# Two key blocks ahead of the output products in a cross-attention kernel

## The chip, the cores and the metric

The kernel runs on one core of one Trainium2 chip. The metric is device time in microseconds (us) of one execution, as the median of several runs.

## The reference

The layer takes 2 sequences of 256 tokens with 512 features, `x`, and a context of 4096 tokens with 256 features for each. It computes, in float32, with a layer norm ahead of each part:

```python
x = x + cross_attention(norm(x), ctx)   # 16 query heads, 8 key/value heads, head size 128
x = x + self_attention(norm(x))         # 16 heads of 32, causal, with a distance decay
x = x + mixture_of_experts(norm(x))     # 8 experts, 2 a token, and a shared expert
# cross attention: q = x @ Wq; k = ctx @ Wk; v = ctx @ Wv; each k, v head serves two q heads
# out = softmax(q k^T / sqrt(128)) v, and then out @ Wo
```

Only the cross attention is touched by the change.

## The kernel before

Every float32 product is made of three products of split operands: each operand is a high part (rounded) and a low part (the remainder), and low x high, high x low and high x high are summed in PSUM. ScalarE copies the high part out, VectorE (for some operands GpSimd) subtracts it to make the low part, so almost every operand passes two engines before TensorE may use it.

The cross attention (`cross`) goes over 2 batches of 8 key/value heads. A step of the work, `group`, is one head: it scores head `u+1` and, beside that, applies the probabilities of head `u`, and it adds the output of head `u-1` to `X`. Its parts, by name and by line:

- `keys_make` (L942): 6 matmuls make a key block of 512 context tokens; there are SB = 8 in a head. ScalarE copies the high part (`keys_high`, L597), VectorE makes the low one (`keys_low`, L742).
- `score` (L950): 3 matmuls make the scores of 128 query rows (4 such tiles `t`, two heads by two row tiles) against a key block; VectorE adds the mask, writes them to SBUF and keeps their maximum (`scores_out`, L746). After the last block `maxima` (L753) makes the row maxima, on which ScalarE's exponentials (`exp_piece`, L568) depend.
- `turn` (L961): 4 transposes turn 128 columns of the probabilities, a chunk; 32 in a head. ScalarE copies the high part (`pt_high`, L584), VectorE makes the low one (`pt_low`, L734). A turn that begins a piece of exponentials waits for all four of that piece; piece 0 covers block 0, and piece 1, which `exp_ahead` takes between the copies of the first four chunks, covers block 1 and so chunks 4 to 7.
- `pv` (L970): 3 matmuls apply a turned chunk to the values, two chunks behind the turn. The values' high parts are ScalarE's (`values_high`), their low parts GpSimd's.
- `project` (L910): the output products, 3 matmuls for each of 4 row tiles. They need the high and low part of the attention output (`output_high` L618 on ScalarE, `output_low` L774 on VectorE); `residual` (L765) adds them to `X` on VectorE.
- `query_high` and `query_low` (L606, L778) split the query of the next head; the first score of a group waits for it.

Key blocks, output products and scores share a ring of 4 PSUM banks (`RING`). Each use has a place number in the group, given by `k_at`, `o_at` and `s_at`; `free` lets TensorE write a place when VectorE has read the place 4 before it. So the order of the places, TensorE's order and VectorE's order have to agree, and the order on every engine is written out by hand. Engines run their instructions in that order, and wait on semaphores.

In a group with output products (`op`) and values (`pv`), that is 6 in each batch, TensorE's order at the start is: key block 0, the four output products, turn 0, turn 1, key block 1, turn 2, value product 0, turn 3, key block 2, value product 1, turn 4, the first score. ScalarE: an exponential, the output's high part, an exponential, key block 0, two exponentials, and then for each of the first four chunks the copy and an exponential of piece 1, with key blocks 1 and 2 behind chunks 1 and 3 (`KEYS_BESIDE`) and the query behind that. The first two groups of a batch differ: one only scores, and one has no output products; both make three key blocks in front. Around the batch boundary (`first_part` for the second batch) and in the last group, the output products stand two by two behind turns 0 and 1.

Of the kernel before, what the change touches and what calls it, by code (L numbers as in the profile page):

```python
# [235 lines left out]
def cross(nc, ctx_in, mask, wk, wv, wo, q_dram, v_dram, attn_w, X, ident, prob):  # L236
# [12 lines left out]
    KEYS_BESIDE = (1, 3)  # L249
# [25 lines left out]
    def k_at(n, op):  # L275
        if n < 3:
            return n + (QT if op and n else 0)
        return 7 + NC + 5 * (n - 3) - (0 if op else QT)

    def o_at(t):  # L280
        return 1 + t
# [18 lines left out]
    with ExitStack() as ctx:  # L300
# [266 lines left out]
        def _(act):  # L567
# [91 lines left out]
            def group(u, R, op, pv, last=False):  # L659
# [5 lines left out]
                elif op:  # L665
                    exp_piece(u, 0, 0)
                    output_high(u - 1)
                    exp_piece(u, 0, 1)
                    keys_high(R, 0, op)
                    for t in range(2, QT):  # L670
                        exp_piece(u, 0, t)
                else:
                    for n in range(3):
                        exp_piece(u, 0, n)
                        keys_high(R, n, op)
                    exp_piece(u, 0, 3)
                for n in range(SB):
                    if n == 2 and pv:
                        output_weight_high(u, R + (o_at(QT - 1) + 1) if op else R)
                    for q in range(NC):  # L680
                        if pv:
                            pt_high(u, n * NC + q)
                            exp_ahead(u, n, q)
                            if n == 0 and op and q in KEYS_BESIDE:
                                keys_high(R, KEYS_BESIDE.index(q) + 1, op)
                            if n == 0 and q == NC - 1:
                                query_high(u + 1, R)
                            if q == NC - 1:
# [36 lines left out]
        def _(v):  # L725
# [87 lines left out]
            def first_part(b):  # L813
                u = b * HKV - 1
                R = first_base(b)
                for n in range(SB + V_LAG):
                    if b and n == 0:
                        output_low(u - 1)
                    if n == (2 if b else 0):
                        values_weight_low(b, 0)  # L820
                    if n == (6 if b else 3):
                        values_weight_low(b, 1)
                    for q in range(NC):
                        if b and n < SB:
                            pt_low(u, n * NC + q)
                        if b and n == 0 and q < 2:
                            for t in range(2 * q, 2 * q + 2):
                                residual(b - 1, R, t, t, u - 1)
# [16 lines left out]
            def group(b, u, R, op, pv):  # L845
# [4 lines left out]
                keys_low(b, R, u + 1, 0, op)  # L850
# [3 lines left out]
                if not (op and pv):  # L854
                    for n in range(1, 3):
                        keys_low(b, R, u + 1, n, op)
                for n in range(SB):
                    for t in range(NC):
                        if pv:
                            pt_low(u, n * NC + t)  # L860
                            if n == 0 and op and t in KEYS_BESIDE:
                                keys_low(b, R, u + 1, KEYS_BESIDE.index(t) + 1, op)
                            if n == 0 and t == NC - 1:
                                query_low(b, u + 1)
                            if n >= 1:
# [25 lines left out]
            output_low(u - 1)  # L891
            for k in range(SCH):
                if k < 2:
                    for t in range(2 * k, 2 * k + 2):
# [1137 lines left out]
```

## Time and profile before

| | |
|---|---|
| median of 3 runs | 2131.12 us |
| lowest and highest run | 2127.91 and 2131.88 us |
| the profiled execution's own time | 2130.71 us |
| its span, first to last instruction | 2129.0 us |
| granted TensorE clock, mean over the span | 0.984 |
| TensorE matmuls busy | 2014.4 us, 95% |
| VectorE busy | 1203.2 us, 57% |
| ScalarE busy | 990.7 us, 47% |
| GpSimd busy | 293.2 us, 14% |

The busy share counts a matmul from its start to its modelled end, and matmuls overlap; a stretch with a high share can still hold short stalls, and these are found in the timeline, where a row's bracket gives the idle time of the engine ahead of it and what ended it. The share is also an average over stages with different limits: the cross attention fills the first 1500 us or so, the self-attention and the experts the rest.

### The profile page before, as it was taken

To read this page: it belongs to the slowest core of one execution; us is meant where nothing else is said; L and a number is where in the kernel's file an instruction comes from. 1 tells how busy PE (TensorE), PEld (TensorE's weight loads), DVE (VectorE), ACT (ScalarE), POOL (GpSimd) and SP (SyncE) were. 2 spreads that over 40 slices of the span, in tenths; PEclk is the share of its full clock that TensorE was granted. 3 is DMA by queue.
4 is the path that set the end of the run, shared out by engine and by line. 5 is a ranking of instruction groups with operands and counts; after the bars stand their busy time and mean duration, and the time that the engine had idled before them with its cause. 6 is when DMAs were issued, how large, how long until landed. Compare 5 with 4: busy or idle time off the path is not lost. (4 is left out here: it accounts for less than half of the span.)

```text
span 2129.0 us, 33049 instructions
## 1 busy us (share of the span) xinstructions
PE 2014.4 (95%) x10596; PEld 1662.4 (78%) x10596; DVE 1203.2 (57%) x2668; ACT 990.7 (47%) x2093; POOL 293.2 (14%) x234
## 2 busy tenths in 40 slices
PE   7899999999999999999999999998787999999998
PEld 6787777877887778877887787786653779999997
DVE  3457667666667655766667666675676440222113
ACT  3202665676576661166676566657254431111111
POOL 0200111211211112011211121112233000000000
PEclk9899999999999999999999999999899999999998
DMA  7452111111111145311111111112102326544440
GB/s 218 165 187 71 35 43 42 47 30 46 42 34 34 60 149 188 124 33 48 43 30 47 37 34 47 35 44 89 30 0 97 152 106 232 197 188 160 160 161 20
DMA packets 121888, 186.64 MB, mean 88 GB/s; under 512 B 11896, under 2 KB 69424, under 8 KB 117712
## 3 DMA queue, kind: packets, MB, share of 16 engines
q1 hardware_dynamic: 119136, 181.06, 25.4%
q10 hardware_dynamic: 2672, 4.55, 0.6%
q8 instruction: 47, 0.77, 0.1%
q14 instruction: 33, 0.27, 0.0%
HBM read 146.78 MB, written 38.80 MB: 87 GB/s over the span
## 5 line engine op out<-in xcount | busy, mean ns | idle before, releaser
L740 DVE TENSOR_TENSOR crs_ptl<-crs_tp,crs_pth 128x512 fp32r<-128x512 f32 x512 | 353.0, 690 | 221.4 <-ACT crs_pth L588 221.1
L588 ACT ACTIVATE crs_pth<-crs_tp 128x512 fp32r<-128x512 f32 x504 | 300.8, 597 | 290.8 <-PE crs_tp L967 287.7
L509 POOL TENSOR_TENSOR crs_vl<-crs_vraw,crs_vh 128x512 fp32r<-128x512 f32 x128 | 165.7, 1295 | 1115.4 <-ACT crs_vh L595 1115.4
L958 PE MATMUL crs_ring<-crs_kh,crs_ql 128*128 128x512 f32 x512 | 234.2, 457 | 16.0 <-DVE crs_ql L780 16.0
L967 PE MATMUL crs_tp<-all_ident,crs_prob 128*128 128x128 f32 x1024 | 198.3, 275 | 21.1 <-ACT crs_more L574 21.1
L967 PEld LDWEIGHTS crs_tp<-all_ident,crs_prob 128*128 128x128 f32 x1024 | 139.9, 140 | 97.8 <-ACT crs_more L574 37.6
L977 PE MATMUL crs_ov<-crs_ptl,crs_vh 128*128 128x512 f32 x512 | 208.3, 407 | 2.0 <-DVE crs_ptl L740 1.5
L977 PE MATMUL crs_ov<-crs_pth,crs_vh 128*128 128x512 f32 x512 | 202.6, 396 | 0.0
L958 PE MATMUL crs_ring<-crs_kh,crs_qh 128*128 128x512 f32 x512 | 201.8, 394 | 0.0
L958 PE MATMUL crs_ring<-crs_kl,crs_qh 128*128 128x512 f32 x512 | 201.1, 393 | 0.0
L977 PE MATMUL crs_ov<-crs_pth,crs_vl 128*128 128x512 f32 x512 | 200.5, 392 | 0.0
L967 PE MATMUL crs_tp<-all_ident,crs_more 128*128 128x128 f32 x1024 | 196.7, 274 | 0.0
L574 ACT ACTIVATE crs_prob<-crs_prob,crs_nmax 128x512 f32<-128x512 f32 (+1 forms) x192 | 165.6, 863 | 65.3 <-DVE crs_nmax L755 65.3
L750 DVE CUSTOM_DVE_ANT_0 crs_prob<-crs_ring,crs_maskb 128x512 f32<-128x512 f32 x256 | 172.7, 683 | 4.8 <-PE crs_ring L958 4.7
L750 DVE CUSTOM_DVE_ANT_0 crs_more<-crs_ring,crs_maskb 128x512 f32<-128x512 f32 x256 | 172.6, 682 | 0.0
L1785 ACT ACTIVATE ex_hT<-moe_bank,moe_b_cols 128x160 f32<-128x160 f32 x128 | 43.4, 390 | 266.1 <-PE moe_bank L1941 266.1
L574 ACT ACTIVATE crs_more<-crs_more,crs_nmax 128x512 f32<-128x512 f32 (+1 forms) x192 | 165.8, 864 | 0.0
L744 DVE TENSOR_TENSOR crs_kl<-crs_ring,crs_kh 128x512 fp32r<-128x512 f32 x128 | 88.5, 692 | 132.9 <-ACT crs_kh L599 132.9
L1941 PE MATMUL moe_bank<-moe_bufT,moe_w 128*128 128x160 f32 x1024 | 146.8, 301 | 0.6 <-ACT moe_bufT L1780 0.6
L1941 PEld LDWEIGHTS moe_bank<-moe_bufT,moe_w 128*128 128x128 f32 x1024 | 141.2, 190 | 5.3 <-issue 2.6
L967 PEld LDWEIGHTS crs_tp<-all_ident,crs_more 128*128 128x128 f32 x1024 | 128.4, 141 | 0.0
L799 DVE COPY crs_more<-crs_ring 128x512 f32<-128x512 f32 x128 | 88.1, 691 | 69.4 <-PE crs_ring L939 47.6
(265 smaller groups left out, 3535.9 us busy)
## 6 DMA issues: line engine op xcount, KB each, us to landing
moe_w<-in_L_ffn_w SPq DMA_DIRECT2D x48, 1024.0 KB, 11.6
v_scratch<-crs_more SPq DMA_DIRECT2D x64, 512.0 KB, 2.9
crs_vraw<-v_scratch SPq DMA_DIRECT2D x128, 256.0 KB, 2.7
ex_w<-in_L_ffn_w SPq DMA_DIRECT2D x16, 1024.0 KB, 12.0
crs_prob<-in_ctx SPq DMA_DIRECT2D x32, 256.0 KB, 3.8
crs_wo<-in_L_xattn_Wo SPq DMA_DIRECT2D x16, 512.0 KB, 4.3
moe_w<-in_L_ffn_sw SPq DMA_DIRECT2D x8, 1024.0 KB, 13.1
qry_wq<-in_L_xattn_Wq SPq DMA_DIRECT2D x16, 256.0 KB, 4.3
```

The lines of the kernel that those rows point to most:

```text
L509: nc.gpsimd.tensor_tensor(vl[:, n % VR, :, :], vraw[:, :, :], vh[:, n % VR, :, :].bitcast(F32), ALU.subtract).then_inc(s["v_lo"], 1)
L574: act.activation(w, w, ACT.Exp, bias=nmax[:, t:t + 1], accum_out=rs[:, t, PIECE_OF[n]:PIECE_OF[n] + 1]).then_inc(s["p_ready"], 1)
L588: act.activation(pth[:, k % PT, :], tp[k % PT][:, :], ACT.Copy).then_inc(s["pt_hi"], 1)
L740: v.tensor_tensor(ptl[:, k % PT, :], tp[k % PT][:, :], pth[:, k % PT, :].bitcast(F32), ALU.subtract).then_inc(s["pt_lo"], 1)
L744: v.tensor_tensor(kl[:, n % KR, :], ring[k_at(n, op) % RING][:, :], kh[:, n % KR, :].bitcast(F32), ALU.subtract).then_inc(s["ring_free"], 1)
L750: v.tensor_tensor_reduce(probs(t, n * BANK, (n + 1) * BANK), ring[at % RING][:, :], maskb[:, n * BANK:(n + 1) * BANK], op0=ALU.add, op1=AL ...
L799: v.tensor_copy(v_out(i), ring[at % RING][:, :].rearrange("p (j n) -> p j n", j=4)).then_inc(s["ring_free"], 1)
L958: m = pe.matmul(ring[at % RING][:, :], a[:, t // RT, rows], w[:, n % KR, :], start=i == 0, stop=i == 2)
L967: m = pe.transpose(tp[k % PT][:, t * P:(t + 1) * P], probs(t, k * P, (k + 1) * P), ident[:, :])
L977: m = pe.matmul(ov[:, :], a[:, k // NC % VR, k % NC, :], w[:, k % PT, :], start=k == 0 and i == 0, stop=k == SCH - 1 and i == 2)
L1785: m = act.activation(hT[:, 2 * n + q, :], h_ps[n % 2][:, q * SL:(q + 1) * SL], ACT.Gelu, bias=b1_cols[:, bass.ds(e * FC + (2 * n + q), 1)])
L1941: m = pe.matmul(h_ps[n % 2][:, q * SL:(q + 1) * SL], w1[i][:, c, fc * P:(fc + 1) * P], bufT[:, i, c, :], start=c == 0, stop=c == KC - 1)
```

## The change

In a steady group the second key block is made ahead of the output products too (`AHEAD = 2`), the output products move one place back, and the third key block stands behind turn 1 (`KEYS_BESIDE = 1`), where the query's two parts stand as well now, two chunks sooner than before. ScalarE copies key block 1 ahead of the last exponential of piece 0. A group without output products has two key blocks in front instead of three, and the third behind turn 1. At the start of the second batch and in the last group all four output products and their residuals stand ahead of turn 0. The number and kind of instructions stay the same.

```diff
--- before.py
+++ after.py
@@ -246,7 +246,8 @@
     PT = 3
     LAG = 2
 
-    KEYS_BESIDE = (1, 3)
+    AHEAD = 2
+    KEYS_BESIDE = 1
     QUADS = 2
     VST = 2
 
@@ -274,11 +275,11 @@
 
     def k_at(n, op):
         if n < 3:
-            return n + (QT if op and n else 0)
+            return n + (QT if op and n >= AHEAD else 0)
         return 7 + NC + 5 * (n - 3) - (0 if op else QT)
 
     def o_at(t):
-        return 1 + t
+        return AHEAD + t
 
     def s_at(n, t, op):
         return 7 + NC * n + min(n, SB - 3) + t - (0 if op else QT)
@@ -665,14 +666,15 @@
                 elif op:
                     exp_piece(u, 0, 0)
                     output_high(u - 1)
-                    exp_piece(u, 0, 1)
-                    keys_high(R, 0, op)
-                    for t in range(2, QT):
-                        exp_piece(u, 0, t)
+                    for n in range(AHEAD):
+                        exp_piece(u, 0, 1 + n)
+                        keys_high(R, n, op)
+                    exp_piece(u, 0, 3)
                 else:
-                    for n in range(3):
+                    for n in range(AHEAD):
                         exp_piece(u, 0, n)
                         keys_high(R, n, op)
+                    exp_piece(u, 0, 2)
                     exp_piece(u, 0, 3)
                 for n in range(SB):
                     if n == 2 and pv:
@@ -681,10 +683,9 @@
                         if pv:
                             pt_high(u, n * NC + q)
                             exp_ahead(u, n, q)
-                            if n == 0 and op and q in KEYS_BESIDE:
-                                keys_high(R, KEYS_BESIDE.index(q) + 1, op)
-                            if n == 0 and q == NC - 1:
+                            if n == 0 and q == KEYS_BESIDE:
                                 query_high(u + 1, R)
+                                keys_high(R, 2, op)
                             if q == NC - 1:
                                 if n < SB - 1:
                                     values_high(u, n + 1)
@@ -816,6 +817,8 @@
                 for n in range(SB + V_LAG):
                     if b and n == 0:
                         output_low(u - 1)
+                        for t in range(QT):
+                            residual(b - 1, R, t, t, u - 1)
                     if n == (2 if b else 0):
                         values_weight_low(b, 0)
                     if n == (6 if b else 3):
@@ -823,9 +826,6 @@
                     for q in range(NC):
                         if b and n < SB:
                             pt_low(u, n * NC + q)
-                        if b and n == 0 and q < 2:
-                            for t in range(2 * q, 2 * q + 2):
-                                residual(b - 1, R, t, t, u - 1)
                         if n >= V_LAG:
                             values_out(b, (n - V_LAG) * NC + q, v_at(n - V_LAG, q))
                         if q == 1 and CTX_LAG <= n < SB + CTX_LAG:
@@ -847,21 +847,20 @@
                     query_low(b, u + 1)
                 if op and pv:
                     output_low(u - 1)
-                keys_low(b, R, u + 1, 0, op)
+                for n in range(AHEAD):
+                    keys_low(b, R, u + 1, n, op)
                 if op:
                     for t in range(QT):
                         residual(b if pv else b - 1, R, o_at(t), t, u - 1 if pv else u)
-                if not (op and pv):
-                    for n in range(1, 3):
-                        keys_low(b, R, u + 1, n, op)
+                if not pv:
+                    keys_low(b, R, u + 1, 2, op)
                 for n in range(SB):
                     for t in range(NC):
                         if pv:
                             pt_low(u, n * NC + t)
-                            if n == 0 and op and t in KEYS_BESIDE:
-                                keys_low(b, R, u + 1, KEYS_BESIDE.index(t) + 1, op)
-                            if n == 0 and t == NC - 1:
+                            if n == 0 and t == KEYS_BESIDE:
                                 query_low(b, u + 1)
+                                keys_low(b, R, u + 1, 2, op)
                             if n >= 1:
                                 scores_out(R, n - 1, t, op)
                         else:
@@ -889,10 +888,9 @@
                     group(b, g + (u0 - 1), ring_base(b, g), True, True)
             u = G - 1
             output_low(u - 1)
+            for t in range(QT):
+                residual(B - 1, LAST - 2 * QT, t, t, u - 1)
             for k in range(SCH):
-                if k < 2:
-                    for t in range(2 * k, 2 * k + 2):
-                        residual(B - 1, LAST - 2 * QT, t, t, u - 1)
                 if high_on_vector(k):
                     pt_split(u, k)
                 else:
@@ -979,15 +977,14 @@
 
             def first_part(b):
                 u = b * HKV - 1
+                if b:
+                    for t in range(QT):
+                        project(first_base(b), t, t, u - 1)
                 for n in range(SB + V_LAG):
                     for q in range(NC):
                         k = n * NC + q
                         if b and n < SB:
                             turn(u, k)
-                        if b and n == 0 and q < 2:
-
-                            for t in range(2 * q, 2 * q + 2):
-                                project(first_base(b), t, t, u - 1)
                         if n >= V_LAG:
                             values_make(b, (n - V_LAG) * NC + q, 0, v_at(n - V_LAG, q))
                         if b and LAG <= k < SCH + LAG:
@@ -1000,20 +997,20 @@
 
             def group(b, u, R, op, pv_too):
                 pe.wait_ge(s["w_lo"], wk_count(u + 1))
-                keys_make(R, 0, op)
+                for n in range(AHEAD):
+                    keys_make(R, n, op)
                 if op:
                     for t in range(QT):
                         project(R, o_at(t), t, u - 1 if pv_too else u)
-                if not (op and pv_too):
-                    for n in range(1, 3):
-                        keys_make(R, n, op)
+                if not pv_too:
+                    keys_make(R, 2, op)
                 for n in range(SB):
                     for t in range(NC):
                         k = n * NC + t
                         if pv_too:
                             turn(u, k)
-                            if n == 0 and op and t in KEYS_BESIDE:
-                                keys_make(R, KEYS_BESIDE.index(t) + 1, op)
+                            if n == 0 and t == KEYS_BESIDE:
+                                keys_make(R, 2, op)
                             if n == 1 and t == 0:
                                 pe.wait_ge(s["q_lo"], q_count(b, u + 1))
                             if n >= 1:
@@ -1042,12 +1039,11 @@
                 with pe.Fori(2, HKV) as g:
                     group(b, g + (u0 - 1), ring_base(b, g), True, True)
             u = G - 1
+            for t in range(QT):
+                project(LAST - 2 * QT, t, t, u - 1)
             for k in range(SCH + LAG):
                 if k < SCH:
                     turn(u, k)
-                if k < 2:
-                    for t in range(2 * k, 2 * k + 2):
-                        project(LAST - 2 * QT, t, t, u - 1)
                 if k >= LAG:
                     pv(u, k - LAG)
             for t in range(QT):
```

## Rows read from the trace of the kernel before

**Rows 1.** Busy time by stretch, six steady groups; length, then engines, granted clock, DMA share, GB/s:
```profile
...
278.55:729.30 450.75, 438.46 (x2282) 358.17 (x2281) 309.47 (x684) 293.50 (x599) 79.84 (x59) 1.00 0.14 39
...
```

**Rows 2.** Waits: engine, line, releaser: us in total, times, longest:
```profile
...
PE crs_ring L958 <- DVE crs_ql L780: 16.0, 14, 1.2
...
PE crs_ring L916 <- DVE crs_ptl L776: 11.3, 13, 1.4
...
```

**Rows 3.** Timeline of TensorE, a steady group's start: start, us, what [idle before]:
```profile
...
429.02 0.62 PE L947 MATMUL crs_ring<-crs_ctxh,crs_wl 128*128 128x512 f32 x2
...
429.48 0.61 PE L947 MATMUL crs_ring<-crs_ctxl,crs_wh 128*128 128x512 f32 x2
...
431.38 0.49 PE L916 MATMUL crs_ring<-crs_woh,crs_ptl 128*128 128x512 f32 x1 [0.84 <-DVE crs_ptl L776]
...
434.24 0.38 PE L967 MATMUL crs_tp<-all_ident,crs_prob 128*128 128x128 f32 x2
...
435.03 0.71 PE L947 MATMUL crs_ring<-crs_ctxh,crs_wl 128*128 128x512 f32 x2
...
436.49 0.38 PE L967 MATMUL crs_tp<-all_ident,crs_prob 128*128 128x128 f32 x2
...
440.27 0.44 PE L967 MATMUL crs_tp<-all_ident,crs_prob 128*128 128x128 f32 x2
...
442.16 0.49 PE L958 MATMUL crs_ring<-crs_kh,crs_ql 128*128 128x512 f32 x1 [1.23 <-DVE crs_ql L780]
...
```

**Rows 4.** Timeline of ScalarE, the same stretch:
```profile
...
431.04 0.58 ACT L599 ACTIVATE crs_kh<-crs_ring 128x512 fp32r<-128x512 f32 x1
...
434.87 0.60 ACT L588 ACTIVATE crs_pth<-crs_tp 128x512 fp32r<-128x512 f32 x1 [1.84 <-PE crs_tp L967]
...
440.01 0.21 ACT L574 ACTIVATION_READ_ACCUMULATOR crs_more<-crs_more,crs_nmax 128x1 f32 x1
...
440.58 0.65 ACT L610 ACTIVATE crs_qh<-crs_qf 128x512 fp32r<-128x512 f32 x1
...
```

**Rows 5.** Timeline of VectorE, the same stretch:
```profile
...
430.47 0.69 DVE L776 TENSOR_TENSOR crs_ptl<-crs_ov,crs_pth 128x512 fp32r<-128x512 f32 x1 [1.45 <-ACT crs_pth L620]
...
431.65 0.69 DVE L744 TENSOR_TENSOR crs_kl<-crs_ring,crs_kh 128x512 fp32r<-128x512 f32 x1 [0.49 <-ACT crs_kh L599]
...
432.38 2.81 DVE L772 SCALAR_TENSOR_TENSOR all_X<-crs_ring,crs_rinv,all_X 128x512 f32<-128x512 f32 x4
...
```

**Rows 6.** Timeline of TensorE, second batch's group without output products:
```profile
...
922.52 0.44 PE L967 MATMUL crs_tp<-all_ident,crs_prob 128*128 128x128 f32 x2 [1.39 <-ACT crs_more L574]
...
923.76 0.50 PE L958 MATMUL crs_ring<-crs_kh,crs_ql 128*128 128x512 f32 x1 [0.59 <-DVE crs_ql L780]
...
```

**Rows 7.** Timelines of VectorE and TensorE, second batch's start and last group:
```profile
...
730.32 0.69 DVE L776 TENSOR_TENSOR crs_ptl<-crs_ov,crs_pth 128x512 fp32r<-128x512 f32 x1 [0.83 <-ACT crs_pth L620]
...
733.15 0.44 PE L967 MATMUL crs_tp<-all_ident,crs_prob 128*128 128x128 f32 x2 [3.50 <-ACT crs_more L574]
...
740.03 0.44 PE L967 MATMUL crs_tp<-all_ident,crs_prob 128*128 128x128 f32 x2 [0.75 <-ACT crs_more L574]
...
1440.25 0.44 PE L967 MATMUL crs_tp<-all_ident,crs_prob 128*128 128x128 f32 x2 [3.50 <-ACT crs_more L574]
...
1448.24 0.44 PE L967 MATMUL crs_tp<-all_ident,crs_prob 128*128 128x128 f32 x2
...
```

**Rows 8.** Busy time by stretch, columns as in rows 1:
```profile
...
203.74:278.55 74.81, 70.81 (x363) 57.61 (x363) 48.27 (x109) 48.45 (x99) 13.35 (x10) 0.98 0.14 41
...
912.26:985.48 73.22, 69.21 (x363) 56.41 (x363) 48.18 (x109) 48.46 (x99) 13.36 (x10) 1.00 0.14 42
...
1441.40:1444.80 3.40, 3.40 (x11) 2.72 (x10) 2.10 (x3) 1.81 (x5) 0.00 (x0) 0.50 0.02 5
...
1458.50:1460.80 2.30, 0.12 (x2) 0.01 (x1) 1.98 (x3) 2.30 (x5) 0.00 (x0) 1.00 0.00 0
...
1462.00:1465.30 3.30, 3.30 (x13) 2.83 (x12) 1.38 (x2) 1.81 (x4) 0.63 (x1) 0.50 0.27 79
...
```

## The prediction

> **What bounds the kernel now.** I read the table by stretch first. Between 278.55 and 729.30 us six equal cross-attention groups run, and TensorE is busy 438.46 of 450.75 us at a granted clock of 1.00 [rows 1]; the second batch repeats these six after 985.48. So in twelve of the sixteen groups the time is TensorE's instruction stream plus its stalls, 75.1 us a group. The list of waits says where the stalls are: the scores wait for the low part of the query, 16.0 us in 14 waits, and the output products for the low part of the attention output, 11.3 us in 13 [rows 2]. Then I followed one group boundary on TensorE [rows 3], ScalarE [rows 4] and VectorE [rows 5]; all twelve boundaries show the same two stalls. At 431.38 the output products start after 0.84 us of idling for VectorE's remainder; at 442.16 the first score starts after 1.23 us for the query's low part [rows 3]. In between ScalarE is the tight engine: from 434.87 to 440.22 it copies four turned chunks, takes four exponentials (the second piece, which the fifth turn needs) and copies one key block, without a gap [rows 4].
>
> **The change, part by part: a steady group (twelve).** Times are those of the boundary at 429.02.
>
> TensorE. A key block is six matmuls, 0.46 per two [rows 3], so 1.38. Two in front end at 429.02 + 2.76 = 431.78, just after the remainder lets the products go at 431.38: the first stall is filled. The four products took 2.86 (431.38 to 434.24), so the first turn comes at about 434.6 instead of 434.24, or 0.04 less if a product stream that did not stall saves its restart.
>
> The bank. The fourth product now takes the bank of key block 1, and waits for VectorE's remainder of it. That remainder is one exponential and one copy behind the one of block 0. ScalarE's run of 5.33 holds four such pairs, one key copy and the last accumulator read: (5.33 - 0.48 - 0.1) / 4 = 1.19 a pair [rows 4]. So it runs from 431.65 + 1.19 = 432.84 to 433.53; with the 0.22 that the products took to answer VectorE (430.47 + 0.69 to 431.38) it frees the bank at 433.75. The fourth product is due at 431.78 + 2.14 = 433.92. It is not delayed, with 0.17 to spare; each tenth beyond that costs 1.2 us over twelve groups.
>
> VectorE. Four residual updates stand behind that remainder: they begin at about 433.45 instead of 432.38 [rows 5], take 2.81, and the low part of chunk 0 follows until 436.95. The first value product needs it at 434.6 + 0.79 (two turns) + 1.46 (key block 2) + 0.36 (a turn) = 437.2 [rows 3]. It is hidden by that key block; without the block it would be 1.4 us late, which would come out of the stall below.
>
> ScalarE. The copy of block 1 goes ahead of the fourth exponential, where ScalarE was waiting anyway (idle 1.84 before 434.87), so nothing there. Then the old run of 5.33, from the first chunk's copy to the end of the last accumulator read, loses the copy of block 1, gains that of block 2, which stood behind it, and gains the query's copy. That is 0.65 long, and with the 0.12 by which neighbours overlap here, 0.53. It starts 0.63 after the first turn as before: 434.6 + 0.63 + 5.33 + 0.53 = 441.09.
>
> What waits last. The fifth turn follows the last accumulator read by 0.05 (440.22 to 440.27) and takes 0.40; the query's low part is long done by then, so the score follows at 441.09 + 0.05 + 0.40 = 441.54 instead of 442.16. A group gains **0.6 us**, not the whole of both stalls: they become one, before the fifth turn, waiting for ScalarE. Its length: the stream from the first to the fifth turn, 6.03, less the key block that left, 1.46, ends at 434.6 + 4.57 = 439.17; the turn comes at 441.14, so about 2.0 us of idling. Behind the score TensorE is the bound again, so the 0.6 is kept. Twelve groups: 12 x 0.61 = 7.3. Bounds: nothing, if the run on ScalarE or the bank is later than worked out; 2.4 a group if both stalls went.
>
> SyncE's next query load stands behind the third value load and goes out as before; no transfer is added. GpSimd follows the value copies, which move by under 0.2.
>
> **The two groups without output products** (from 203.74 and 912.26). The third key copy leaves the front, and 0.48 sooner the first turn, but it comes back in the chunks, and the query's copy with it; so the last exponential, and with it the fifth turn at 922.52, comes 0.53 later. The score used to follow that turn by 1.24 [rows 6], and follows now by 0.40. Gain 1.24 - 0.53 - 0.40 = 0.3 each, 0.6 in all.
>
> The two groups that only score: in the first batch the order stays; in the second TensorE has no stall there, and the same blocks stand in another order. Nothing.
>
> **The ends.** At the start of the second batch TensorE idles 3.50 us before the first turn, and the products then stand between the turns [rows 7]. In front, they start 0.91 after VectorE's remainder, as in the steady groups, at 730.32 + 0.91 = 731.23, and end at 734.09: the turn moves from 733.15 to 734.09. But ScalarE's copies no longer wait for turns behind products: 734.09 + 0.65 + 4.85 (its run without a key copy) + 0.05 gives the fifth turn at 739.64 instead of 740.03: 0.4. In the last group the same stall precedes 1440.25, so the products start at 1438.33 and end at 1441.19; with one copy of 0.49 taken by VectorE the fifth turn comes at 1441.19 + 0.65 + 4.36 + 0.05 = 1446.25 instead of 1448.24: 2.0, about half of it because the clock fell to 0.50 there at 1441.40 [rows 8]. Both ends are ScalarE's afterwards, so the gain is kept. Bounds: 0 and 2.9 each, the length of the products.
>
> **The clock.** It shows two levels, 1.00 (2.4 GHz) and 0.50 (1.2 GHz). The stalls of 1.23 never lowered it in the six groups [rows 1]. It fell at 1441.40, after the stall of 3.50; from 1458.50 to 1460.80 TensorE did almost nothing, and at 1462.00 the clock was 0.50 [rows 8]. The new stall of 2.0 lies between 1.23 and 2.3. A fall has a clean price, and the same stalls don't always bring one: the two groups without output products are equal in instructions, one had a mean clock of 0.98 and one of 1.00, and they take 74.81 and 73.22 us [rows 8]: 1.59. In that pair no single stall was above 1.5; the last two, 1.39 and 0.59, stand 0.7 apart [rows 6], and together they are as long as the new one. So a fall in some of the twelve is well possible; I take no more than before in the likeliest case, as 2.0 is below the single stalls that preceded a fall, and one pair of stalls in two did not lower it.
> The Trainium skill (TensorE: Matmul & The Clock Gate, "A second HAM failure mode: psum-queue depth-cycling") tells of a kernel in which short idling between matmul groups made the clock go back and forth, with throughput lost each time. The trace has not shown that for the stalls of up to 1.23; by the rule the new stall would do it in every group, and the sum would be 10.3 less 12 x 1.59, a loss of 8.8.
>
> **Sum.** 7.3 + 0.6 + 0.4 + 2.0 = 10.3 us off 2130.71, the profiled execution's own time: 2120.4. The median of the runs is 0.41 above that execution, so **2121 us**.
>
> **The rivals.**
> *The clock falls in some groups.* For it: the new stall is one of 2.0 where there were 0.84 and 1.23. Against: the single stalls that preceded a fall were 2.3 and more. Three to eight falls at 1.59: 2125.6 to 2133.5. Chance 0.25, about a third of that still faster by over 0.2%.
> *It falls in nearly every group* (the other side): same place, same price; from ten falls on it decides, 2120.8 + 15.9 = 2136.7, twelve give 2139.9. For it speaks the rule cited; against it that the same stalls lowered it in one of two equal groups only. Chance 0.08.
> *The stall only moves.* The wait for block 1's bank has 0.17 to spare and ScalarE's run was worked out without a gap; if the one is missed by 0.4 and the other has 0.3 of waits, the 0.6 is gone and only the ends and odd groups count, 2128, or 2131 if they don't either. Chance 0.13.
> *It goes later still:* the copy of key block 2 stands on ScalarE ahead of the third chunk. It is asked for about 1.2 us after TensorE ended that block; were the block later by 2 us, since its bank needs the first residual update, each group would lose 0.8, 10 us in all: 2131 to 2141. Chance 0.04.
> *As forecast*, with no more than two falls: 2117 to 2125. Chance 0.5.
>
> **Chances and range.** About 0.2% (4.3 us) is what a measurement of this kernel can tell from no change. Faster: 0.5 + 0.08 = 0.58. Same: the rest of the middle falls, 0.17, and most of the moved stall, 0.29 in all. Slower: 0.08 + 0.04, and 0.01 from the moved stall, 0.13. The range reaches from 2116 (forecast, and one old fall of 1.6 not coming back, with 0.1 a group more) to 2132, which leaves out the many falls; the likeliest case alone has 2117 to 2125.
>
> **What would show it.** Right: six groups take about 446 to 447 instead of 450.75; the list of waits has no score waiting for the query and no product for the output's remainder in the steady groups, and instead turns wait for ScalarE's exponentials, about 2 us, twelve times; granted clock 1.00 there. Wrong: a granted clock under 1.00 in these stretches, the fourth product waiting for a key block's remainder, or ScalarE waiting between the first chunk's copy and the last exponential.

## The result and the profile after

| | before | changed |
|---|---|---|
| median of the runs compared | 2131.93 us (14 runs) | 2125.73 us (14 runs, 2122.18 to 2128.7) |
| ratio, 95% interval | | 0.9975 (0.9967 to 0.9983) |
| profiled execution, its span | 2130.71, 2129.0 us | 2128.06, 2126.3 us |
| mean granted clock | 0.984 | 0.981 |

The change makes the kernel faster: the medians differ by 6.2 us, the ratio says 0.25% or 5.3 us. That is inside the range given, but only about half of the 10 us forecast.

The list of waits of the changed kernel (engine, line, releaser: us in total, times, longest) shows the stalls exchanged as foreseen. The scores' wait for the query, 16.0 us in [rows 2], is gone, and the products' wait, 11.3 us there, has shrunk to 4.2. In their place turns wait longer for ScalarE's exponentials, 39.7 us in 23 waits where there were 21.1 in 12; each of the twelve steady groups now has one such wait of about 1.87.

```profile
PE crs_tp L965 <- ACT crs_more L575: 39.7, 23, 3.6
...
PE crs_ring L914 <- DVE crs_ptl L777: 4.2, 3, 1.4
```

Before, the first of these two read:

```profile
PE crs_tp L967 <- ACT crs_more L574: 21.1, 12, 3.6
```

The boundary that answers to [rows 3] begins 0.67 us sooner in this trace, at 428.35 instead of 429.02. TensorE there (start, us, what, idle before):

```profile
428.35 0.61 PE L945 MATMUL crs_ring<-crs_ctxh,crs_wl 128*128 128x512 f32 x2
...
431.07 0.39 PE L914 MATMUL crs_ring<-crs_woh,crs_ptl 128*128 128x512 f32 x1
...
433.80 0.38 PE L965 MATMUL crs_tp<-all_ident,crs_prob 128*128 128x128 f32 x2
...
440.36 0.44 PE L965 MATMUL crs_tp<-all_ident,crs_prob 128*128 128x128 f32 x2 [1.86 <-ACT crs_more L575]
...
440.77 0.47 PE L956 MATMUL crs_ring<-crs_kh,crs_ql 128*128 128x512 f32 x1
```

ScalarE in the same stretch: the run that the fifth turn waits for, from the first chunk's copy over the query's copy to the last accumulator read.

```profile
434.44 0.60 ACT L589 ACTIVATE crs_pth<-crs_tp 128x512 fp32r<-128x512 f32 x1 [1.59 <-PE crs_tp L965]
...
436.82 0.62 ACT L611 ACTIVATE crs_qh<-crs_qf 128x512 fp32r<-128x512 f32 x1
...
440.09 0.22 ACT L575 ACTIVATION_READ_ACCUMULATOR crs_more<-crs_more,crs_nmax 128x1 f32 x1
```

The products follow the key blocks without a stall, and one stall of 1.86 is left before the fifth turn. So the local mechanism is the forecast one. The table by stretch (length, busy time of the five engines, granted clock, DMA share, GB/s) shows what it was worth: three steady groups one by one, both batches of six, the two groups without output products, the start of the second batch and the end of the stage.

```profile
277.63:352.12 74.49, 72.62 (x382) 59.79 (x382) 51.22 (x115) 49.09 (x100) 13.37 (x10) 1.00 0.15 42
352.12:428.17 76.05, 74.18 (x382) 60.96 (x381) 51.30 (x115) 49.09 (x100) 13.36 (x10) 0.98 0.14 40
428.17:502.56 74.39, 72.53 (x382) 59.75 (x381) 51.21 (x115) 49.09 (x100) 13.36 (x10) 1.00 0.14 41
277.63:727.37 449.74, 438.53 (x2282) 360.89 (x2281) 307.46 (x684) 294.32 (x599) 79.50 (x59) 0.99 0.14 39
982.99:1434.28 451.29, 440.07 (x2282) 362.06 (x2281) 307.54 (x684) 294.32 (x599) 79.45 (x59) 0.99 0.14 39
...
204.73:277.63 72.90, 68.68 (x363) 56.30 (x363) 47.90 (x109) 48.61 (x99) 13.38 (x10) 1.00 0.14 42
909.56:982.99 73.43, 70.26 (x363) 57.62 (x363) 47.99 (x109) 48.72 (x99) 13.37 (x10) 0.98 0.14 42
...
1434.28:1489.73 55.45, 46.35 (x251) 36.17 (x249) 34.54 (x54) 38.98 (x83) 11.42 (x9) 0.97 0.27 86
...
727.37:909.56 182.19, 173.59 (x847) 143.25 (x846) 115.97 (x211) 60.34 (x120) 28.66 (x15) 0.99 0.45 144
```

The last two stretches stood as follows before the change:

```profile
729.30:912.26 182.96, 173.10 (x847) 143.24 (x846) 115.47 (x211) 60.40 (x120) 28.62 (x15) 0.99 0.44 143
1436.40:1493.87 57.47, 47.57 (x251) 37.21 (x249) 34.42 (x54) 39.53 (x83) 11.43 (x9) 0.94 0.25 83
```

Seven of the twelve steady groups take 74.4 us at a granted clock of 1.00; five take 76.0 at 0.98. Before, all twelve took 75.13 (450.75 / 6) at 1.00 [rows 1]. The two kinds have the same instructions. What differs is seen on TensorE behind the stall, here in a group of the second kind:

```profile
589.18 0.44 PE L965 MATMUL crs_tp<-all_ident,crs_prob 128*128 128x128 f32 x2 [1.88 <-ACT crs_more L575]
...
589.98 0.63 PE L956 MATMUL crs_ring<-crs_kl,crs_qh 128*128 128x512 f32 x1
590.40 0.63 PE L956 MATMUL crs_ring<-crs_kh,crs_qh 128*128 128x512 f32 x1
...
593.32 0.39 PE L956 MATMUL crs_ring<-crs_kl,crs_qh 128*128 128x512 f32 x1
593.55 0.40 PE L956 MATMUL crs_ring<-crs_kh,crs_qh 128*128 128x512 f32 x1
```

Here the turn after the stall still runs at full speed. Then the same score matmul that takes 0.39 at 593.32 takes 0.63, and one starts every 0.42 instead of every 0.23. After some 3.2 us the speed is back. In the second steady group such a stretch stands by itself in the table:

```profile
364.70:367.90 3.20, 3.20 (x11) 2.51 (x10) 1.39 (x3) 1.39 (x4) 1.27 (x1) 0.50 0.14 32
```

The clock is at 1.2 GHz there (0.50), with TensorE busy throughout. Half of 3.2 us is the 1.6 us by which the two kinds of group differ. I call this a fall below, and a group without one undisturbed.

**The account of the two profiled executions**, from these rows and those of before:

| stretch | before to changed, us |
|---|---|
| twelve steady groups | 901.67 to 901.03: -0.6, made of 12 x -0.73 = -8.8 and 5 x 1.6 = +8.0 |
| two groups without output products | 74.81 + 73.22 to 72.90 + 73.43: -1.7 |
| start of the second batch | 182.96 to 182.19: -0.8 |
| last group, up to self-attention | 57.47 to 55.45: -2.0 |
| start of the kernel | 203.74 to 204.73: +1.0 |
| everything after cross-attention | 635.1 to 636.6: +1.4 |

They add up to the 2.65 us between 2130.71 and 2128.06. The change touches neither of the last two stretches, and over the kernels of this study the start lies between 202.2 and 205.6 and the rest between 631.8 and 636.6, so those 2.4 us are spread. The changed kernel's profiled execution is 2.3 above its own median.

### The profile page after: what moved, and what is told of

It is laid out like the page before. It is cut to its first block and busy times, and to the rows that moved or that the text cites. A ratio compares the mean times of both kernels' runs of the same rounds, so it can differ in the third digit from the quotient of the medians.

```text
span 2126.3 us, 33049 instructions
## 1 busy us (share of the span) xinstructions
PE 2015.3 (95%) x10596; PEld 1668.3 (78%) x10596; DVE 1199.1 (56%) x2668; ACT 992.1 (47%) x2093; POOL 292.5 (14%) x234
## 5 line engine op out<-in xcount | busy, mean ns | idle before, releaser
L965 PE MATMUL crs_tp<-all_ident,crs_prob 128*128 128x128 f32 x1024 | 198.8, 276 | 39.7 <-ACT crs_more L575 39.7
```

Of the source, the lines that this page charges most:

```text
L965: m = pe.transpose(tp[k % PT][:, t * P:(t + 1) * P], probs(t, k * P, (k + 1) * P), ident[:, :])
```

## Experiments

The theory: the local gain is real, and the falls behind the new stall give most of it back. The rival: the gain is lost in the order of the work itself, and the clock is only a symptom. In all kernels the twelve steady groups are the place to look. A stall is quoted by the idle time that the trace puts before the turn; the falls are counted over the twelve groups.

**Filling the stall.** The changed kernel, with six more matmuls ahead of the fifth turn. They write the bank that this turn then writes anew, and wait for that bank, as the turn does, but not for ScalarE's exponential.

```diff
                         if pv_too:
+                            if k == NC:
+                                pe.wait_ge(s["pt_lo"], u * SCH + (k - PT + 1))
+                                for i in range(6):
+                                    pe.matmul(tp[k % PT][:, :], wh[:, i % CC, :], ctxh[:, i % CC, 0:BANK], start=True, stop=True)
                             turn(u, k)
```


> The changed kernel, with six matmuls more (1.4 us at the full clock) ahead of the fifth turn of every group that applies probabilities; they write a bank that this turn writes anew, and use operands long in place, so they only fill the stall of 2.0 us there. Theory 1 (five of twelve groups run 1.6 us longer because the granted clock falls after that stall): no group longer than 74.6 us, granted clock 1.00 in all twelve, and about 8 us less than the changed kernel: 2117 to 2119. Theory 2 (the longer groups have another cause, such as the time at which loads land, and the clock only goes along): groups of 76.0 us stay, 2125 to 2127. Theory 3 (the stall is partly TensorE's own answer time and six matmuls lengthen it): every group longer, over 2128.

Measured: 2118.54 us, 0.9935 (0.9922 to 0.9949) of before; no fall. By stretch, the two batches of six; then TensorE at the fifth turn:

```profile
277.53:724.35 446.82, 443.83 (x2318) 365.23 (x2317) 307.32 (x685) 294.15 (x599) 79.57 (x59) 1.00 0.14 40
980.46:1426.95 446.49, 443.54 (x2318) 365.22 (x2317) 307.36 (x684) 294.13 (x599) 79.52 (x59) 1.00 0.14 40
```

```profile
436.70 1.54 PE L1014 MATMUL crs_tp<-crs_ctxh,crs_wh 128*128 128x512 f32 x6
438.75 0.44 PE L965 MATMUL crs_tp<-all_ident,crs_prob 128*128 128x128 f32 x2 [0.51 <-ACT crs_more L575]
```

Work that computes nothing makes the twelve groups 7.7 us shorter (901.03 to 893.31) and the kernel 7.2 faster than the changed one. The turn still waits for ScalarE, and the groups keep the length of an undisturbed one, 74.4. So what was lost is the clock, and the order of the work costs nothing. The same with two matmuls instead of six:

> The changed kernel with two filler matmuls (0.46 us) ahead of the fifth turn in place of six: the same order and, where the clock stays, the same 74.4 us a group, with a stall of 1.6 instead of 2.0. Theory 1 (what lowers the clock is the length of the single stall, and 1.5 is short enough, as where key block 2 is copied late): no fall in the twelve groups, 2116 to 2120. Rival (it is the group's period of 74.4 against the chip's own timing, whatever the stall): falls in about five groups, 2124 to 2127.

Measured: 2115.88 us, 0.9928 (0.9913 to 0.9943); no fall; stall 1.42. The first six groups, then the turn:

```profile
278.26:724.94 446.68, 438.25 (x2294) 360.77 (x2293) 307.29 (x685) 294.12 (x599) 79.56 (x59) 1.00 0.12 40
```

```profile
439.44 0.44 PE L965 MATMUL crs_tp<-all_ident,crs_prob 128*128 128x128 f32 x2 [1.42 <-ACT crs_more L575]
```

Shortening the stall by 0.44 is enough; the length of the group is again that of an undisturbed one.

**The query alone.** The kernel before, with only the query's split moved behind the second chunk (VectorE's part likewise):

```diff
+                            if n == 0 and q == 1:
+                                query_high(u + 1, R)
                             if n == 0 and op and q in KEYS_BESIDE:
                                 keys_high(R, KEYS_BESIDE.index(q) + 1, op)
-                            if n == 0 and q == NC - 1:
-                                query_high(u + 1, R)
```


> The kernel before, with one part of the change alone: the query is split behind the second chunk instead of the fourth, ahead of key block 1; nothing else moves. Theory 1 (ScalarE's run up to the last exponential of the second piece sets the fifth turn; the query is the only thing the score waits for): that run is 0.53 longer, the fifth turn comes at 440.80 in the times of the boundary shown, the score at 441.21 instead of 442.16, 0.95 less a group, and the stalls are 0.84 and 0.66, so that the clock stays at 1.00: twelve groups of 74.2 us, 11.4 us plus 0.6 for the two groups without output products, 2119 to 2121. Rival (the key block in front is what gains, by filling the first stall): the query alone brings 0.2 or less a group, 2129 to 2132.

Measured: 2121.48 us, 0.995 (0.9936 to 0.9963), half a microsecond above what was expected; no fall. TensorE's two stalls at the boundary, and the first six groups:

```profile
428.20 0.49 PE L916 MATMUL crs_ring<-crs_woh,crs_ptl 128*128 128x512 f32 x1 [0.84 <-DVE crs_ptl L776]
...
437.61 0.44 PE L967 MATMUL crs_tp<-all_ident,crs_prob 128*128 128x128 f32 x2 [0.50 <-ACT crs_more L574]
```

```profile
277.30:722.25 444.95, 437.12 (x2282) 358.03 (x2281) 308.93 (x684) 293.51 (x599) 79.47 (x59) 1.00 0.14 40
```

A group takes 74.17 us, 0.96 less than before: more than the whole change gives an undisturbed group. The stalls stay two and short, 0.84 and 0.50.

**The key blocks alone.** The changed kernel, with the query's split back behind the fourth chunk (VectorE's part likewise):

```diff
                             if n == 0 and q == KEYS_BESIDE:
-                                query_high(u + 1, R)
                                 keys_high(R, 2, op)
+                            if n == 0 and q == NC - 1:
+                                query_high(u + 1, R)
```


> The changed kernel with the query's two copies back behind the fourth chunk, so that key block 1 in front and the ends are what is left of the change. Theory 1: the fifth turn comes at 440.61 in the times of the boundary shown and the score, which waits for the query again, at 441.97 instead of 442.16: a group gains 0.2 where the clock stays, in two stalls of 1.4 and 0.9 close together, which lower it in some groups: 2124 to 2134, and the gain of the change in a steady group is the query's. Rival (the key block in front is the larger part): groups of 74.4 to 74.6 without a fall.

Measured: 2128.16 us, 0.9987 (0.9978 to 0.9996), which holds the gain of the ends; two falls. An undisturbed group, one with a fall, and the boundary's stalls:

```profile
352.34:427.17 74.83, 72.81 (x382) 59.77 (x381) 51.39 (x115) 48.95 (x100) 13.35 (x10) 1.00 0.14 40
651.63:727.91 76.28, 74.27 (x382) 60.84 (x380) 51.39 (x115) 48.72 (x99) 12.66 (x9) 0.98 0.11 34
```

```profile
438.87 0.44 PE L967 MATMUL crs_tp<-all_ident,crs_prob 128*128 128x128 f32 x2 [1.35 <-ACT crs_more L575]
...
440.18 0.49 PE L958 MATMUL crs_ring<-crs_kh,crs_ql 128*128 128x512 f32 x1 [0.67 <-DVE crs_ql L782]
```

The second key block in front gives 0.30 a group, and two stalls close together, 1.35 and 0.67, can lower the clock too.

**The ends alone.** The kernel before, with only the products moved ahead of the turns at the start of the second batch and in the last group. TensorE's part of the last group is shown; the other end and VectorE's residuals move likewise.

```diff
             u = G - 1
+            for t in range(QT):
+                project(LAST - 2 * QT, t, t, u - 1)
             for k in range(SCH + LAG):
                 if k < SCH:
                     turn(u, k)
-                if k < 2:
-                    for t in range(2 * k, 2 * k + 2):
-                        project(LAST - 2 * QT, t, t, u - 1)
```


> The kernel before, with the last part of the change alone: at the start of the second batch and in the last group the four output products and their residuals stand ahead of the first turn. Theory 1: 0.4 and 2.0 us less at the two ends and nothing elsewhere: 2.4 less, 2129 to 2130. Rival (the ends give nothing, since ScalarE's work sets their length and the first turn comes later): 2131 to 2133.

Measured: 2128.36 us, 0.9984 (0.9975 to 0.9993). The steady groups keep their 75.15. The start of the second batch takes 182.49 (from 182.96), the last group this:

```profile
1434.46:1489.78 55.32, 46.09 (x250) 36.05 (x249) 34.55 (x54) 39.05 (x83) 11.42 (x9) 0.97 0.26 86
```

That is 0.5 and 2.1 us where 0.4 and 2.0 were forecast; the ratio's interval is 1.5 to 5.3 us.

**A shorter stall by order.** The changed kernel, with key block 2 split behind the fourth chunk's exponential, so that its copy no longer stands in the run that the fifth turn waits for (VectorE's part likewise):

```diff
                                 query_high(u + 1, R)
+                            if n == 0 and q == NC - 1:
                                 keys_high(R, 2, op)
```


> The changed kernel, with the two copies of key block 2 (high part on ScalarE, low part on VectorE) behind the fourth chunk's exponential instead of behind the second's; TensorE makes the block where it did. Theory 1: ScalarE's run up to the fifth turn is shorter by one copy, 0.48, so is the stall (1.5 instead of 2.0), and a group without a fall takes 73.9 instead of 74.4; falls are fewer or none: 2112 to 2118. Rival (the fifth turn does not wait for ScalarE's run but for something at a fixed time): groups as in the changed kernel, 2125 to 2127.

Measured: 2110.96 us, 0.9906 (0.9891 to 0.9921); no fall; stall 1.37.

```profile
276.34:720.10 443.76, 435.50 (x2282) 358.47 (x2281) 307.85 (x684) 293.46 (x599) 79.49 (x59) 1.00 0.14 40
```

```profile
436.04 0.44 PE L967 MATMUL crs_tp<-all_ident,crs_prob 128*128 128x128 f32 x2 [1.37 <-ACT crs_more L575]
```

A group takes 73.95. Twelve times 0.45 less than an undisturbed group of the changed kernel is 5.4 us, and the five falls saved are 8.0: together 13.4 of the 14.8 between the medians. As a control, four matmuls of the filling kind in this kernel, where there is no fall to prevent:

> The kernel with key block 2's copies late, with four filler matmuls (0.9 us) ahead of the fifth turn of every group, as a control: there the clock fell in none of the twelve groups. Theory 1 (filler gains only where it prevents a fall): no change, 2110 to 2113. Rival (the filler gains by itself, for example by keeping TensorE's weight loads moving): some us less.

Measured: 2110.57 us, 0.9909 (0.9891 to 0.9928), groups of 73.95 as without them, stall 0.46. Filling changes nothing where the clock does not fall.

```profile
275.94:719.65 443.71, 440.92 (x2306) 363.07 (x2305) 307.81 (x684) 293.70 (x599) 79.59 (x59) 1.00 0.14 40
```

**The query's copy in ScalarE's idle time.** In addition the query's copy stands ahead of the first chunk's, where ScalarE was idle for 1.6 us (against the changed kernel; the lines that move key block 2 are those above):

```diff
+                if pv:
+                    query_high(u + 1, R)
                 for n in range(SB):
...
-                            if n == 0 and q == KEYS_BESIDE:
-                                query_high(u + 1, R)
```


> The kernel with key block 2's copies late, and the query's high part copied on ScalarE ahead of the first chunk's copy, where ScalarE waits for the first turn. Theory 1: ScalarE's run up to the fifth turn is shorter by the query's 0.53, the stall about 1.0, a group 73.4 instead of 73.95, no falls: 7 us less than with key block 2 late alone, 2103 to 2105. Rival (the run is not the bound any more, and the score or the value products wait for something else, such as VectorE's four residuals): groups stay at 73.9, 2110 to 2112.

Measured: 2105.2 us, 0.9876 (0.9858 to 0.9895); no fall; stall 0.86, groups of 73.40 (440.55 / 6 = 73.43 in the batch shown). This is the fastest version, 20 us below the changed kernel.

```profile
277.53:718.08 440.55, 435.38 (x2282) 358.47 (x2281) 307.24 (x685) 293.47 (x599) 79.46 (x59) 1.00 0.14 40
```

```profile
435.67 0.44 PE L967 MATMUL crs_tp<-all_ident,crs_prob 128*128 128x128 f32 x2 [0.86 <-ACT crs_more L575]
```

**A longer stall, and how many falls there are.** The changed kernel, with a value copy moved into ScalarE's run, and the changed kernel profiled twice more:

```diff
                                 keys_high(R, 2, op)
-                            if q == NC - 1:
+                                values_high(u, 1)
+                            if q == NC - 1 and n > 0:
```


> The changed kernel with the copy of the second value block on ScalarE moved ahead of the third chunk's copy instead of behind the fourth's exponential: ScalarE's run up to the fifth turn is 0.52 longer and so is the stall, 2.5 instead of 2.0, with the same work. Theory 1: a group without a fall takes 74.9 and the clock falls in more than five of twelve, seven or more: 2135 to 2143. Rival (falls don't depend on the stall's length): five again, 2132 to 2134; or, if the run is not what the fifth turn waits for, no change, 2125 to 2127.

Measured: 2128.04 us, 0.9985 (0.9974 to 0.9995). The stall is 2.39 as meant, but only one group of twelve has a fall; the others take 74.94.

```profile
1133.75:1210.08 76.33, 73.94 (x382) 60.89 (x381) 51.39 (x114) 49.09 (x100) 13.36 (x10) 0.98 0.14 40
1210.08:1285.02 74.94, 72.55 (x382) 59.75 (x381) 51.31 (x115) 49.09 (x100) 13.35 (x10) 1.00 0.14 40
```

```profile
440.72 0.44 PE L966 MATMUL crs_tp<-all_ident,crs_prob 128*128 128x128 f32 x2 [2.39 <-ACT crs_more L575]
```

This missed: I had taken falls to become more frequent with the stall's length. So one more execution of it, and two of the changed kernel:

> The changed kernel once more, for a second profile. Theory 1: a fall in some of the twelve groups, each 1.6 us longer than the others, the same groups or others. Rival (the five groups of the first profile are an accident of that execution): no fall.

> The changed kernel a third time, for a third profile. Theory 1: again a fall in some of the twelve groups, each 1.6 us longer than the others. Rival (an accident of the first execution): no fall.

> The kernel with the stall of 2.5 us once more. If the one fall in twelve of its first profile is typical, a longer stall does not bring more falls, and one or two again; if it was chance, five or more.

Measured, one run each: 2124.74, 2126.43 and 2125.19 us, with five, five and one fall. One group with a fall of each:

```profile
425.38:501.38 76.00, 74.13 (x382) 60.97 (x381) 51.28 (x114) 49.09 (x100) 13.36 (x10) 0.98 0.12 40
```

```profile
500.32:576.32 76.00, 74.13 (x382) 60.97 (x381) 51.31 (x114) 49.10 (x100) 13.37 (x10) 0.98 0.12 40
```

```profile
1208.46:1284.80 76.34, 73.95 (x382) 60.89 (x381) 51.40 (x115) 49.10 (x100) 13.36 (x10) 0.98 0.13 39
```

In the changed kernel the number of falls repeats, and it is no toss of a coin in each group. Counted through the twelve, the groups with a fall are 2, 5, 7, 9, 11 in the first profile, 3, 5, 7, 9, 11 in the second and 4, 6, 7, 9, 12 in the third (groups 1 to 6 are the first batch): two groups have one each time, and never two neighbours within a batch.

For the longer stall, one in twelve may be too low. Both its profiles are of executions, 2125.47 and 2125.19, below the kernel's median of 2128.04. That there are fewer falls than in the changed kernel fits the other executions too: their mean granted clock over the whole kernel is 0.985 on average (eleven, 0.982 to 0.987), against 0.983 (fourteen, 0.981 to 0.984).

## Why the prediction was right or wrong, point by point

**Right: what bounds a steady group, and the shape of the stall.** The products follow without a wait. With the 0.67 added, the first turn comes at 434.47 (forecast 434.6), the last accumulator read ends at 440.98 (441.09), and the score starts at 441.44 (441.54). The stall was forecast from the stream's regular starts: the next matmul could have started 0.23 after the last at 438.10, so TensorE lost 2.03 (2.0); the trace's 1.86 counts from that matmul's modelled end. The bank of block 1 cost nothing, but nearly did: by the same working it is free at 432.87 + 0.22 = 433.09, and the fourth product starts at 433.12, so 0.03 was to spare where 0.17 was forecast. An undisturbed group gains 0.73 where 0.61 was forecast; most of the difference is the first turn, since the forecast kept the old 2.86 for products that now start without a stall and take 2.73 (431.07 to 433.80).

**Right in size: the ends.** Together 2.4 us forecast; 2.8 in the profile after, 2.6 with the ends alone. In the last group the fifth turn comes 9.72 after the group's start (1434.28 to 1444.00), forecast 9.85, before 11.84, and the fall that stood there at 1441.40 is gone.

**Half right: the two groups without output products.** Forecast 0.6; they gain 1.7. Without falls the forecast holds: the first takes 72.90 at a clock of 1.00, 0.32 less than the 73.22 of the group that had no fall before. The rest of its 1.9 is the fall that it lost, as the range allowed for. The second has a fall now, and takes only 0.5 more than the first. Its two stalls show why:

```profile
913.73 0.44 PE L965 MATMUL crs_tp<-all_ident,crs_prob 128*128 128x128 f32 x2 [2.37 <-ACT crs_more L575]
...
920.88 0.44 PE L965 MATMUL crs_tp<-all_ident,crs_prob 128*128 128x128 f32 x2 [0.80 <-ACT crs_more L575]
```

The fall came behind the first of them, 2.37 long (1.5 before the change), and the slowed work ran into the second, which is 1.85 in the group without a fall and 0.80 here. The second stall took up 1.05 of the 1.6.

**Wrong: the step on the clock.** It named the mechanism, and its price of 1.59 us a fall, read from two equal groups of before [rows 8], was exact for a steady group: 76.0 less 74.4 is 1.6. What failed is the choice in the sentence "I take no more than before in the likeliest case". The runs show five falls in twelve groups in each of three executions. So the term of the steady groups, 7.3 forecast, is 0.6 in the profile: 8.8 gained, 8.0 given back. The sign named for being wrong, a granted clock under 1.00, shows in both batches: 0.99. Filling the stall with matmuls recovers this, and in the kernel without falls the same filling gains nothing, so the cause is shown and not only argued.

The rows on which that choice rested could not carry it. That single stalls ahead of a fall had been 2.3 and more was two cases, and the shorter of them is 2.18 in the trace's own count of idle time (ahead of 1460.80, before), in which the new stall is 1.86. The pair of equal groups pointed the other way: one in two with a fall, from stalls that add up to the new one. Taken as a rate over twelve groups, it gives six falls, 9.5 us; measured were five, 8.0. The rival "the clock falls in some groups", three to eight falls and 2125.6 to 2133.5, holds the result of 2125.73, and it should have been the likeliest case.

The Trainium skill (TensorE: Matmul & The Clock Gate, "A second HAM failure mode: psum-queue depth-cycling") says that short idling between groups of matmuls makes the clock swing and costs throughput. The falls here agree with that in kind. They do not come in every group, as I had let the rule say: 15 of 36, and by the rule taken so the kernel would have been slower, which it is not.

**The other rivals.** The stall did not just move, and key block 2's copy was not late: it starts at 437.34, the moment the query's copy lets it, on an engine without a gap. That copy's place did cost something, though: behind the last exponential it takes 0.45 off each group and the falls with it.

## What to carry to other kernels

When two short stalls are merged into one longer one, the sum of idle time can shrink while the clock pays: count the places where the new stall stands, and put places x rate x price of a fall into the sum, not only beside it as a risk. A later stall can take up part of that price, as in the second group without output products. The cure is to keep the stall short, which here meant taking copies out of the run that the turn waits for (stall 1.86, 1.37, 0.86: 2125.7, 2111.0, 2105.2 us); where the order can't be changed, a couple of matmuls without use in the gap did it as well. And test the parts alone: the query's move by itself was worth more than the whole change.

## What the runs showed of the hardware

How often the clock fell behind the stall, by the idle time that the trace puts before the turn:

| stalls in a group | groups with a fall | kernels |
|---|---|---|
| one of 0.46 to 1.42 | 0 of 60 | filled (six, two), block 2 late, the same filled, query in idle time |
| 0.84 and 0.50 | 0 of 12 | query alone |
| 0.84 and 1.23, further apart | 0 of 24 | before, ends alone |
| 1.35 and 0.67, close together | 2 of 12 | key blocks alone |
| one of 1.86 | 15 of 36 | changed, three executions |
| one of 2.39 | 2 of 24 | longer stall, two executions |

No single stall of up to 1.42 had a fall behind it; that falls are rarer behind 2.39 than behind 1.86 was not expected. Nothing in these runs explains it, nor why two neighbouring groups of a batch never both have a fall: what decides behind which stall the clock falls stays open, and with it whether the count of five would be the same in a kernel whose groups have another length. The length of the group alone does not decide it: with two matmuls in the gap it is 74.4 as in the changed kernel, and no group has a fall. In the changed kernel the work behind the stall mostly began at full speed and slowed up to 0.7 us later; in one of the 15 falls, in the third profile, the first turn was slow already:

```profile
1144.44 0.64 PE L965 MATMUL crs_tp<-all_ident,crs_prob 128*128 128x128 f32 x2 [1.86 <-ACT crs_more L575]
```

TensorE then worked for about 3.2 us at 1.2 GHz, and the group lost 1.6 us each time. Behind the longer stall the first matmul was slow already (0.69 instead of 0.44 us at 1146.49), and the fall cost 1.4.
